# Up weights of five expert pairs parted into a rounded part and a rest, and multiplied as three fp32r products

## The chip, the cores and the metric

The kernel runs on the 8 cores of one Trainium2 chip, one batch row (128 tokens by 256 features) on each, with no exchange between them. The time is device microseconds of the slowest core. A core has TensorE (PE), VectorE (DVE), ScalarE (ACT), GpSimd (POOL) and SyncE (SP), which meet by semaphores; in this kernel all DMAs are issued by SP.

## The reference

Two layers, each a cross attention and a feed forward with a residual. The change touches the last part only, the mixture of experts:

```python
logits = jnp.einsum('ed,btd->bte', gate_w, x)
scores = jax.nn.sigmoid(logits) + gate_b
weights, indices = jax.lax.top_k(scores, 4)             # 16 experts, hidden size 176
shared_out = jax.nn.silu(x @ w1_shared) * (x @ w3_shared) @ w2_shared
h1 = jnp.einsum('btd,edc->btec', x, w1_routed)
h2 = jnp.einsum('btd,edc->btec', x, w3_routed)
h3 = jax.nn.silu(h1 * h2)
experts_out = jnp.einsum('btec,ecd->bted', h3, w2_routed)
routed_out = jnp.einsum('bted,bte->btd', experts_out, router_probs)
x = x + jnp.tanh(g_ffn[1]) * (shared_out + routed_out)
```

Before it come a gated long convolution (x1), a feed forward with ternary weights (x2) and an attention of 32 heads (x3). All is computed in f32, or in parts that keep about its precision.

## The kernel before

The stages follow each other on TensorE: the convolution's products (mix, gather), the ternary feed forward (line 881 up, line 921 down), the attention (lines 981, 992), and from 43.7 us the experts. The ternary stage already parts its activations in two fp32r numbers, a rounded one (xh1) and the rest (xl1), and multiplies both with the ternary weights, which fp32r holds exactly.

The 16 experts are taken as 8 pairs, 352 hidden columns together; step 8 is the shared expert (STEPS is 9). SP loads the weights of pair c into wpair[c] with one DMA each (the loop at line 353), in the order 0 to 7 and then the shared ones. For each step c:

- `up(c)` on TensorE (line 1020; its matmuls are line 1033): for w = 0 and 1 (w1 and w3) and both halves of the 256 features, x (xr3, as stationary operand) times 352 columns of wpair[c] in f32, into two PSUM banks that two steps share. up(c) waits for pr of c - 2 (line 1028), up(2) also for th (line 1030).
- `first(c)`: ScalarE copies the w = 0 half (line 501), VectorE multiplies it by the other half from PSUM into pr (line 767). `second(c)`: ScalarE's Silu into sg (line 507), VectorE times prob into gg (line 777). The transposes on TensorE (line 1047) turn 128 columns of gg at a time, ScalarE copies them into gt (`third`, line 517), and `down(c)` (line 1057) accumulates.
- TensorE's order is written out at line 1062: up(i), down(i - 3), transposes(i - 2), so that up(0), up(1), up(2) come first, then the transposes of pair 0, up(3), down(0), and so on.
- Ahead of the first gg, VectorE chooses the experts (`choose`, line 780): sc, top, take, rep, mask, mask, then pr of pair 0 (`first(0)`, line 790), tsum, its reciprocal, prob. Each of these small instructions waits for the one before (`link`).
- x of this stage is x3 normalized: x3 (line 747), xc (line 557), two transposes, xr3 half by ScalarE (line 490) and half by VectorE (line 750); ScalarE's sum of squares (line 492), then var on VectorE, and the reciprocal root on GpSimd, `rsqrt(3, 3)` (line 397, recorded as line 371), rs3h and rs3sq on VectorE.

GpSimd does little: constants, memsets, the diagonal (lines 375 and 381), one difference of the keys (line 395), three reciprocal roots. It has nothing to do between 30.6 and 44.2 us and nothing after 44.8.

TensorE's `keep_warm` products (line 817) fill its waits in the earlier stages; there is none among the ups, downs and transposes.

Of the kernel before, what the change touches and what calls it, by code (L numbers as in the profile page):

```python
# [19 lines left out]
P = 128  # L20
CORES = 8
D = 256
# [45 lines left out]
SHARED = PAIRS  # L68
STEPS = PAIRS + 1

LN_EPS, RMS_EPS = 1e-5, 1e-6
# [20 lines left out]
def build(nc, x_in, ctx_in, vt_in, pack, ssm, w1, w3, w2, wkv_in, small_in, shared_in, pairs_in, out):  # L92
    stack = ExitStack()
    with stack:
# [125 lines left out]
        pvT = place("pvT", VT * P)  # L220
        gg_s = place("gg_s", SDB * P)
        at = plan["at"]
        plan["at"] = ffn_at
# [7 lines left out]
        g_s = place("g_s", SDB * P).rearrange("p (j t) -> p j t", j=SDB)  # L231
        assert plan["at"] <= at
        plan["at"] = at
# [81 lines left out]
        gg_ready, ggT_done, gt_done, mdown_done = sem("gg_ready"), sem("ggT_done"), sem("gt_done"), sem("mdown_done")  # L315
        o_ready, g_pad = sem("o_ready"), sem("g_pad")
        chain = sem("dve_chain")

        def half_of(w, h):

            n = (WUP, WUP, HB * D)[w] // 2
            return slice(h * n, (h + 1) * n)

        block = stack.enter_context(nc.Block())
# [35 lines left out]
        def _(pool):  # L360
# [27 lines left out]
            for r in range(VS):  # L388
# [6 lines left out]
            nc.gpsimd.tensor_tensor(kst[:, :, 2, :].bitcast(F32R), kraw.rearrange("p (h d) -> p h d", d=AD), kst[:, :, 0, :],  # L395
                                    ALU.subtract).then_inc(klo_done, 1)
            rsqrt(3, 3)

        @block.scalar
        def _(act):  # L400
# [90 lines left out]
            act.wait_ge(xc_ready, 4)  # L491
            nc.scalar.activation(xsq, xc[3], ACT.Square, accum_out=ssq).then_inc(ssq_done, 1)

            def first(c):
# [26 lines left out]
            nc.scalar.activation(th, gate_at, ACT.Tanh, scale=rs3h).then_inc(th_ready, 1)  # L521
            second(0)
            for c in range(1, STEPS + 2):
                if c == SHARED:
                    third(c - 2)
                if c < STEPS:
                    first(c)
                if c >= 2 and c != SHARED:
                    third(c - 2)
                if c < SHARED:  # L530
                    second(c)

        @block.vector
        def _(dve):
# [219 lines left out]
            nc.vector.tensor_scalar(rs3h, rstd[3], 0.5, None, ALU.mult)  # L754
            nc.vector.tensor_scalar(rs3sq, rstd[3], rstd[3], None, ALU.mult).then_inc(rs3_ready, 1)

            def first(c):
# [22 lines left out]
            def choose():  # L780

                dve.wait_ge(th_ready, 1)
                s = sc[:, 0:NE]
                link(nc.vector.scalar_tensor_tensor(s, th, 0.5, bias_half, ALU.mult, ALU.add))
                link(nc.vector.max(top, sc))
                link(nc.vector.tensor_copy(take[:, 0:TOPK], top[:, 0:TOPK]))
                link(nc.vector.match_replace(rep, take, sc, TAKEN))
                link(nc.vector.tensor_tensor(mask, rep[:, 0:NE], s, ALU.not_equal))
                link(nc.vector.tensor_tensor(mask, mask, s, ALU.mult))
                first(0)  # L790
                link(nc.vector.tensor_reduce(tsum, top[:, 0:TOPK], AX.X, ALU.add))
                link(nc.vector.reciprocal(tsum, tsum))
                nc.vector.tensor_scalar(prob, mask, tsum, None, ALU.mult).then_inc(prob_ready, 1)
# [12 lines left out]
        def _(pe):  # L806
# [213 lines left out]
            def up(c):  # L1020
                if c == SHARED:
                    pe.wait_ge(s_shared, 16)
                    terms = [[(xr3[:, k, :], wshared[:, (w * KD + k) * HE:(w * KD + k + 1) * HE]) for k in range(KD)] for w in range(2)]
                else:
                    pe.wait_ge(s_pair[c], 16)
# [120 lines left out]
```

## Time and profile before

| what | value |
|---|---|
| median of 3 runs | 81.74 us (81.74 to 91.38) |
| the profiled execution, its own time | 81.75 us |
| its span on the slowest core | 80.0 us (cores 79.4 to 80.0) |
| busy: TensorE, VectorE, ScalarE, GpSimd | 72.2, 42.2, 39.2, 6.9 us |
| one DMA of a pair's weights (six of the eight), of the shared ones | 1088 KB, 608 KB |

The span goes from the first to the last instruction of the slowest core; the profiled execution's own time is 1.75 us longer. Busy time leaves out waits and the issuing of DMAs. PEld is TensorE's load of the stationary operand, which overlaps its products. An f32 product is recorded as two matmuls, an fp32r product as one. L12 is line 12 of the kernel before. In the rows, "idle before <- X" names what ended an engine's idle time.

### The profile page before, as it was taken

Reading aid. Unit: us, or ns where it says so; the run is one execution under the profiler, and the core shown is the slowest. Engines: PE = TensorE matmul, PEld = TensorE weight load, DVE = VectorE, ACT = ScalarE, POOL = GpSimd, SP = SyncE. Lnnn points to the kernel's source line nnn. Section 1 sums busy time; section 2 is a strip of 40 time slices with the busy share of each in tenths; the row PEclk is TensorE's granted clock in tenths of the full one; section 3 lists DMA queues with packets and bytes.
Section 4 is the critical chain, followed back from the end, with each engine's and each line's share of the span. In section 5 each row is a group of like instructions: output and inputs, shape, how many; then the busy total and the mean of one; then the engine's idle time right before and its main releaser. Section 6 shows DMA issues by size and latency. Waiting matters only on the chain.

```text
span 80.0 us, 1446 instructions; the slowest of 8 cores (79.4 to 80.0 us)
## 1 busy us (share of the span) xinstructions
PE 72.2 (90%) x527; PEld 56.0 (70%) x527; DVE 42.2 (53%) x133; ACT 39.2 (49%) x89; POOL 6.9 (9%) x25
## 2 busy tenths in 40 slices
PE   4999799999899696689997999999999999999960
PEld 4978675999699466555485666667777777798830
DVE  0334978999995788994265286531505051322020
ACT  6268444885579355559963306544242424272200
POOL 6052700040000003000000200000000000000000
DMA  0979899999999999999998300000000000000001
GB/s 19 139 255 318 274 291 276 326 337 342 349 346 309 344 346 307 358 338 335 340 340 286 154 10 0 0 0 0 0 0 8 0 0 0 0 0 0 0 0 66
DMA packets 3462, 13.62 MB, mean 170 GB/s; under 512 B 384, under 2 KB 1024, under 8 KB 2688
## 3 DMA queue, kind: packets, MB, share of 16 engines
q1 hardware_dynamic: 3456, 13.54, 52.6%
q8 instruction: 4, 0.07, 0.3%
q14 instruction: 2, 0.02, 0.1%
HBM read 13.41 MB, written 0.13 MB: 169 GB/s over the span
## 4 chain that ended last, share of the span: by engine, by line
PE 79%; DVE 15%; issue 2%; ACT 1%; DVEq 0%
PE ps L1033 26%; PE ps L1057 13%; PE ps L817 7%; PE ps L881 6%; PE ps L825 5%; PE ps L992 4%; PE ps L831 3%; PE ps L1047 3%; PE ps L921 3%; PE ps L981 2%; DVE tapped L562 2%; DVE queries L723 2%; PE ps L840 2%; PE ps L947 1%; PE ps L917 1%
## 5 line engine op out<-in xcount | busy, mean ns | idle before, releaser
L1033 PE MATMUL ps<-wpair,xr 128*128 128x352 f32 (+1 forms) x64 | 20.1, 462 | 0.2 <-DVE xr L750 0.2
L1033 PEld LDWEIGHTS ps<-wpair,xr 128*128 128x128 f32 x64 | 11.7, 190 | 5.9 <-DVE xr L750 0.3
L817 PE MATMUL ps<-ones 128*128 128x128 f32 x74 | 12.2, 317 | 1.1 <-DVE ones L565 1.1
L817 PEld LDWEIGHTS ps<-ones 128*128 128x128 f32 x74 | 10.9, 225 | 1.5 <-DVE ones L565 1.1
L1057 PE MATMUL ps<-wpair,gt 128*128 128x256 f32 x44 | 10.8, 379 | 0.0
L517 ACT COPY gt<-ps 128x384 f32<-128x384 f32 (+1 forms) x8 | 3.6, 450 | 13.2 <-PE ps L1047 13.2
L777 DVE TENSOR_TENSOR gg<-sg,prob 128x352 f32<-128x352 f32 x8 | 4.2, 525 | 10.5 <-ACT sg L507 10.4
L1057 PEld LDWEIGHTS ps<-wpair,gt 128*128 128x128 f32 x44 | 8.2, 190 | 1.8
L562 DVE TENSOR_TENSOR tapped<-ps,toe 128x512 f32<-128x512 f32 (+5 forms) x11 | 5.8, 586 | 2.3 <-PE ps L825 2.3
L767 DVE TENSOR_TENSOR pr<-ps,s 128x352 f32<-128x352 f32 x8 | 4.2, 525 | 5.3 <-PE ps L1033 5.2
L419 ACT ACTIVATE tern<-wf 128x682 fp32r<-128x682 f32 (+1 forms) x6 | 4.8, 794 | 3.9 <-DMA wf<-in_w 3.9
L507 ACT ACTIVATE sg<-pr,rs3sq 128x352 f32<-128x352 f32 x8 | 4.7, 589 | 2.7 <-DVE pr L767 2.6
L486 ACT ACTIVATE pexp<-ps 128x512 f32<-128x512 f32 x8 | 4.5, 598 | 1.3 <-PE ps L981 1.0
L501 ACT COPY s<-ps 128x352 f32<-128x352 f32 x8 | 3.6, 450 | 2.5 <-PE ps L1033 2.5
L825 PE MATMUL ps<-xc,keys 32*128 32x256 f32 (+7 forms) x64 | 3.7, 380 | 0.5 <-DVE tapped L562 0.5
L825 PEld LDWEIGHTS ps<-xc,keys 32*128 32x128 f32 x64 | 3.1, 234 | 1.2 <-DVE tapped L562 0.7
L1047 PE MATMUL ps<-pk,gg 128*128 128x128 f32 x22 | 3.5, 273 | 0.0
L371 POOL TENSOR_TENSOR rstd<-var,nhalf 128x1 f32<-128x1 f32 x3 | 2.0, 676 | 17.4 <-DVE var L752 13.6
L1047 PEld LDWEIGHTS ps<-pk,gg 128*128 128x128 f32 x22 | 2.8, 140 | 0.9 <-issue 0.2
L992 PE MATMUL ps<-pexp,vz 128*32 128x128 f32 x64 | 3.4, 285 | 0.0
L981 PE MATMUL ps<-queries,kT 64*128 64x256 f32 x16 | 2.8, 368 | 0.4 <-DVE queries L723 0.4
L803 DVE SCALAR_TENSOR_TENSOR x<-ps,tgate,x 128x256 f32<-128x256 f32 x1 | 0.5, 484 | 4.7 <-PE ps L1057 4.7
(165 smaller groups left out, 104.4 us busy)
## 6 DMA issues: line engine op xcount, KB each, us to landing
wpair<-in_pairs SPq DMA_DIRECT2D x6, 1088.0 KB, 25.3
wf<-in_w SPq DMA_DIRECT2D x4, 341.0 KB, 7.1
wpair<-in_pairs SPq DMA_DIRECT2D x1, 976.0 KB, 14.7
wpair<-in_pairs SPq DMA_DIRECT2D x1, 960.0 KB, 25.1
wf<-in_w SPq DMA_DIRECT2D x2, 384.0 KB, 10.4
ctxp<-in_wkv SPq DMA_DIRECT2D x1, 640.0 KB, 11.9
wshared<-in_shared SPq DMA_DIRECT2D x1, 608.0 KB, 30.8
toe<-in_ssm SPq DMA_DIRECT2D x2, 256.0 KB, 4.5
```

The lines of the kernel that those rows point to most:

```text
L419: nc.scalar.activation(tern[w][:, half_of(w, h)], wraw_f[w][:, half_of(w, h)], ACT.Abs, accum_out=asum[:, w, h:h + 1]).then_inc(abs_done, 1)
L486: nc.scalar.activation(pexp[p % PBUF], score_banks(p), ACT.Exp, scale=float(AD) ** -0.5).then_inc(exp_done, 1)
L507: nc.scalar.activation(sg[c % 2], pr[c % 2], ACT.Silu, scale=rs3sq).then_inc(sg_done, 1)
L562: nc.vector.tensor_tensor(tapped[:, g0:g1, OFF[b]:OFF[b] + SPAN[b]], ps[:, bank + g0:bank + g1, at:at + SPAN[b]], toe[:, g0:g1, 0:SPAN[b]] ...
L817: nc.tensor.matmul(ps[:, bank, 0:cols].rearrange("p (r n) -> p r n", n=P), ones, ones.unsqueeze(1).broadcast_to([P, cols // P, P]), start= ...
L825: last = nc.tensor.matmul(ps[:, PART_BANK[part] + i, at:at + SPAN[b]], keys[rows, b].rearrange("p a s -> p (a s)"), xc[0][rows, SB * b:D], ...
L881: last = nc.tensor.matmul(ps[:, 2 * i + w, 0:c1 - c0], x_part[:, k, :], masks[:, k, c0:c1], start=first, stop=final)
L981: last = nc.tensor.matmul(score_banks(p)[:, r], kT[tile, p, :], queries[tile, p], start=True, stop=True, tile_position=(2 * 32 * r, 0), sk ...
L992: last = nc.tensor.matmul(pv_at[p // VS][32 * c:32 * (c + 1)], vz[:, 4 * p + c, :], pexp[p % PBUF][:, c // 2, c % 2, :], start=p % VS == 0 ...
L1033: last = nc.tensor.matmul(hbank(c, w)[:, 0:b.shape[-1]], a, b, start=n == 0, stop=n == len(terms[w]) - 1)
L1047: last = nc.tensor.transpose(gbank(c)[:, j * P:(j + 1) * P], src[:, at:at + P], ident)
L1057: last = nc.tensor.matmul(moe_acc, a, b, start=c == 0 and n == 0, stop=c == STEPS - 1 and n == len(terms) - 1, skip_group_check=True)
```

## The change

For pairs 1, 3, 5, 6 and 7 the up weights (1408 columns) are parted on the chip: whi is the weight rounded to fp32r, wlo is the weight less whi, also as fp32r. x is parted likewise into xh3 and xl3. `up(c)` of such a pair waits for wlo and xl3 and does, for each w and each half of the features, the products xh3 times whi, xh3 times wlo and xl3 times whi, in fp32r: twelve for a pair in place of four in f32. The product of the two rests is left out.

Who does what, always in halves of 704 columns:

- GpSimd: whi of pairs 1 and 3 by copies (`high`), and wlo of all five by differences (`rest`). Pair 1 comes after the eighth queries product of the attention, ahead of the reciprocal root of x3; the rest after that root: both halves of whi and then of wlo for pair 3, then wlo of pairs 5, 6, 7, each half as ScalarE has rounded it.
- ScalarE: xh3 after the sum of squares; whi of pair 5, one half before its copy of up(0), one after sg of pair 0; then one half each at the end of the steps c = 1 to 4, for pairs 6 and 7.
- VectorE: xl3, ahead of the choice of the experts. In the choice, pr of pair 0 moves ahead of the two mask instructions.
- There are three sets of buffers for whi and wlo; pair 6 uses that of pair 1 and pair 7 that of pair 3, after their ups. Two sets lie in new places behind, one over a region that the attention has used. DMAs and their order are unchanged.

```diff
--- before.py
+++ after.py
@@ -67,6 +67,8 @@
 
 SHARED = PAIRS
 STEPS = PAIRS + 1
+PARTED = (1, 3, 5, 6, 7)
+SETS = 3
 
 LN_EPS, RMS_EPS = 1e-5, 1e-6
 ROUND = 1.5 * 2.0 ** 23
@@ -219,6 +221,12 @@
         t2 = tern[2].rearrange("p (j d) -> p j d", j=HB)
         pvT = place("pvT", VT * P)
         gg_s = place("gg_s", SDB * P)
+        whi, wlo = [None] * SETS, [None] * SETS
+        for i in range(2):
+            whi[i] = place(f"whi{i}", UCOLS, F32R)
+        wlo[0] = place("wlo0", UCOLS, F32R)
+        xh3 = place("xh3", D, F32R).rearrange("p (k t) -> p k t", k=KD)
+        xl3 = place("xl3", D, F32R).rearrange("p (k t) -> p k t", k=KD)
         at = plan["at"]
         plan["at"] = ffn_at
 
@@ -229,7 +237,12 @@
         gt = [place(f"gt_{i}", DB * P).rearrange("p (j t) -> p j t", j=DB) for i in range(2)]
         gg = place("gg", GG_PAIRS * C2)
         g_s = place("g_s", SDB * P).rearrange("p (j t) -> p j t", j=SDB)
-        assert plan["at"] <= at
+        wlo[1] = place("wlo1", UCOLS, F32R)
+        assert plan["at"] <= at - (VT + SDB) * P * 4 - 3 * UCOLS * 4 - 2 * D * 4 - 256
+        plan["at"] = later
+        whi[2] = place("whi2", UCOLS, F32R)
+        wlo[2] = place("wlo2", UCOLS, F32R)
+        assert plan["at"] <= ffn_at
         plan["at"] = at
 
         def up_at(c, w, k):
@@ -314,12 +327,20 @@
         mup_done, s1_done, pr_done, sg_done = sem("mup_done"), sem("s1_done"), sem("pr_done"), sem("sg_done")
         gg_ready, ggT_done, gt_done, mdown_done = sem("gg_ready"), sem("ggT_done"), sem("gt_done"), sem("mdown_done")
         o_ready, g_pad = sem("o_ready"), sem("g_pad")
+        whi_pool, whi_act, wlo_done = sem("whi_pool"), sem("whi_act"), sem("wlo_done")
+        xh3_done, xl3_done = sem("xh3_done"), sem("xl3_done")
         chain = sem("dve_chain")
 
         def half_of(w, h):
 
             n = (WUP, WUP, HB * D)[w] // 2
             return slice(h * n, (h + 1) * n)
+
+        def turn_of(c):
+            return PARTED.index(c)
+
+        def column_half(w):
+            return slice(w * KD * C2, (w + 1) * KD * C2)
 
         block = stack.enter_context(nc.Block())
 
@@ -394,7 +415,33 @@
             pool.wait_ge(khi_done, 1)
             nc.gpsimd.tensor_tensor(kst[:, :, 2, :].bitcast(F32R), kraw.rearrange("p (h d) -> p h d", d=AD), kst[:, :, 0, :],
                                     ALU.subtract).then_inc(klo_done, 1)
+
+            def high(c):
+                pool.wait_ge(s_pair[c], 16)
+                for w in range(2):
+                    h = column_half(w)
+                    nc.gpsimd.tensor_copy(whi[turn_of(c)][:, h], wpair[c][:, h]).then_inc(whi_pool, 1)
+
+            def rest(c, w):
+                h = column_half(w)
+                nc.gpsimd.tensor_tensor(wlo[turn_of(c) % SETS][:, h], wpair[c][:, h], whi[turn_of(c) % SETS][:, h].bitcast(F32),
+                                        ALU.subtract).then_inc(wlo_done, 1)
+
+            pool.wait_ge(qT_taken, GRP)
+            high(1)
+            pool.wait_ge(whi_pool, 2)
+            rest(1, 0)
+            rest(1, 1)
             rsqrt(3, 3)
+            high(3)
+            pool.wait_ge(whi_pool, 4)
+            rest(3, 0)
+            rest(3, 1)
+            for n, c in enumerate((5, 6, 7)):
+                pool.wait_ge(s_pair[c], 16)
+                for w in range(2):
+                    pool.wait_ge(whi_act, 2 * n + w + 1)
+                    rest(c, w)
 
         @block.scalar
         def _(act):
@@ -490,6 +537,18 @@
             nc.scalar.copy(xr3[:, 0, :], ps[:, LN3_BANKS[0], 0:P]).then_inc(xr3_done, 1)
             act.wait_ge(xc_ready, 4)
             nc.scalar.activation(xsq, xc[3], ACT.Square, accum_out=ssq).then_inc(ssq_done, 1)
+            act.wait_ge(xr3_done, KD)
+            nc.scalar.copy(xh3, xr3).then_inc(xh3_done, 1)
+
+            def rounded(c, w):
+                act.wait_ge(s_pair[c], 16)
+                if turn_of(c) >= SETS:
+                    act.wait_ge(mup_done, 2 * PARTED[turn_of(c) - SETS] + 2)
+                h = column_half(w)
+                nc.scalar.copy(whi[turn_of(c) % SETS][:, h], wpair[c][:, h]).then_inc(whi_act, 1)
+
+            act.wait_ge(pv_done, PIECES_A)
+            rounded(5, 0)
 
             def first(c):
                 act.wait_ge(mup_done, 2 * c + 1)
@@ -520,6 +579,7 @@
             act.wait_ge(rs3_ready, 1)
             nc.scalar.activation(th, gate_at, ACT.Tanh, scale=rs3h).then_inc(th_ready, 1)
             second(0)
+            rounded(5, 1)
             for c in range(1, STEPS + 2):
                 if c == SHARED:
                     third(c - 2)
@@ -529,6 +589,10 @@
                     third(c - 2)
                 if c < SHARED:
                     second(c)
+                if c in (1, 2):
+                    rounded(6, c - 1)
+                elif c in (3, 4):
+                    rounded(7, c - 3)
 
         @block.vector
         def _(dve):
@@ -753,6 +817,8 @@
             dve.wait_ge(rstd_ready, 3)
             nc.vector.tensor_scalar(rs3h, rstd[3], 0.5, None, ALU.mult)
             nc.vector.tensor_scalar(rs3sq, rstd[3], rstd[3], None, ALU.mult).then_inc(rs3_ready, 1)
+            dve.wait_ge(xh3_done, 1)
+            nc.vector.tensor_tensor(xl3, xr3, xh3.bitcast(F32), ALU.subtract).then_inc(xl3_done, 1)
 
             def first(c):
                 dve.wait_ge(s1_done, c + 1)
@@ -785,9 +851,9 @@
                 link(nc.vector.max(top, sc))
                 link(nc.vector.tensor_copy(take[:, 0:TOPK], top[:, 0:TOPK]))
                 link(nc.vector.match_replace(rep, take, sc, TAKEN))
+                first(0)
                 link(nc.vector.tensor_tensor(mask, rep[:, 0:NE], s, ALU.not_equal))
                 link(nc.vector.tensor_tensor(mask, mask, s, ALU.mult))
-                first(0)
                 link(nc.vector.tensor_reduce(tsum, top[:, 0:TOPK], AX.X, ALU.add))
                 link(nc.vector.reciprocal(tsum, tsum))
                 nc.vector.tensor_scalar(prob, mask, tsum, None, ALU.mult).then_inc(prob_ready, 1)
@@ -1021,6 +1087,12 @@
                 if c == SHARED:
                     pe.wait_ge(s_shared, 16)
                     terms = [[(xr3[:, k, :], wshared[:, (w * KD + k) * HE:(w * KD + k + 1) * HE]) for k in range(KD)] for w in range(2)]
+                elif c in PARTED:
+                    pe.wait_ge(xl3_done, 1)
+                    pe.wait_ge(wlo_done, 2 * turn_of(c) + 2)
+                    high, low = whi[turn_of(c) % SETS], wlo[turn_of(c) % SETS]
+                    terms = [[(x[:, k, :], weights[:, up_at(c, w, k)]) for k in range(KD)
+                              for x, weights in ((xh3, high), (xh3, low), (xl3, high))] for w in range(2)]
                 else:
                     pe.wait_ge(s_pair[c], 16)
                     terms = [[(xr3[:, k, :], wpair[c][:, up_at(c, w, k)]) for k in range(KD)] for w in range(2)]
```

## Rows read from the trace of the kernel before

**Rows 1.** The page of the profile: its head, busy times, and the chain that ended last by engine.

```profile
span 80.0 us, 1446 instructions; the slowest of 8 cores (79.4 to 80.0 us)
PE 72.2 (90%) x527; PEld 56.0 (70%) x527; DVE 42.2 (53%) x133; ACT 39.2 (49%) x89; POOL 6.9 (9%) x25
...
PE 79%; DVE 15%; issue 2%; ACT 1%; DVEq 0%
```

**Rows 2.** The chain that ended last, in order of time: start us, us, what.

```profile
16.19 2.63 PE ps L881 x16
...
43.72 7.42 PE ps L1033 x24
...
51.36 2.37 PE ps L1033 x8
...
57.29 1.29 PE ps L1057 x6
```

**Rows 3.** Timeline of TensorE's ternary stage: start us, us, engine, line, operation.

```profile
16.45 0.48 PE L881 MATMUL ps<-lower,xh 128*128 128x384 f32 x2
...
18.01 0.49 PE L881 MATMUL ps<-lower,xh 128*128 128x384 f32 x2
```

**Rows 4.** Timeline of ScalarE.

```profile
8.50 0.77 ACT L419 ACTIVATE tern<-wf 128x682 fp32r<-128x682 f32 x1 [0.45 <-DMA wf<-in_w]
...
43.75 0.19 ACT L492 ACTIVATION_READ_ACCUMULATOR xsq<-xc 128x1 f32 x1
45.26 0.45 ACT L501 COPY s<-ps 128x352 f32<-128x352 f32 x1 [1.32 <-PE ps L1033]
...
58.95 0.48 ACT L517 COPY gt<-ps 128x384 f32<-128x384 f32 x1 [2.35 <-PE ps L1047]
```

**Rows 5.** The page's slices of 2 us: what the DMA engines moved, in GB/s.

```profile
GB/s 19 139 255 318 274 291 276 326 337 342 349 346 309 344 346 307 358 338 335 340 340 286 154 10 0 0 0 0 0 0 8 0 0 0 0 0 0 0 0 66
```

**Rows 6.** Timeline of GpSimd (POOL): three two-input operations, a memset, the reciprocal root.

```profile
4.70 0.40 POOL L375 TENSOR_TENSOR diag<-ctxm 128x128 f32<-128x128 f32 x1
...
7.54 0.32 POOL L381 TENSOR_TENSOR toe<-toe,diag 128x64 f32<-128x64 f32 x1 [1.47 <-DMA toe<-in_ssm]
...
8.30 0.95 POOL L385 MEMSET vz<- 128x1024 f32 x1
...
29.91 0.73 POOL L395 TENSOR_TENSOR kst<-kraw,kst 128x256 fp32r<-128x256 f32 x1 [12.61 <-ACT kst L460]
44.20 0.55 POOL L371 TENSOR_TENSOR rstd<-var,nhalf 128x1 f32<-128x1 f32 x1 [13.57 <-DVE var L752]
```

**Rows 7.** Timeline of VectorE: the queries products.

```profile
33.78 2.74 DVE L723 TENSOR_TENSOR queries<-ps,pk 128x256 fp32r<-128x256 f32 x8
```

**Rows 8.** Timeline of VectorE: x3, one mask and gg of pair 0.

```profile
41.96 0.48 DVE L747 SCALAR_TENSOR_TENSOR x<-att,tgate,x 128x256 f32<-128x256 f32 x1
...
46.83 0.17 DVE L788 TENSOR_TENSOR mask<-rep,sc 128x16 f32<-128x16 f32 x1
...
48.43 0.53 DVE L777 TENSOR_TENSOR gg<-sg,prob 128x352 f32<-128x352 f32 x1
```

**Rows 9.** Timeline of VectorE: four one-input instructions.

```profile
4.77 0.48 DVE L574 TENSOR_SCALAR xc<-x,mv,rstd 128x256 f32<-128x256 f32 x1 [0.55 <-POOL rstd L371]
...
24.67 0.18 DVE L677 TENSOR_SCALAR nrv<-nss 128x32 f32<-128x32 f32 x1
...
29.98 0.69 DVE L697 TENSOR_SCALAR nrv<-nss,qeps 128x32 f32<-128x32 f32 x1
...
42.49 0.35 DVE L557 TENSOR_SCALAR xc<-x,xsum 128x256 f32<-128x256 f32 x1
```

**Rows 10.** Timeline of core 7, VectorE and GpSimd.

```profile
4.45 0.29 DVE L570 TENSOR_TENSOR keys<-ctxm 128x128 f32<-128x128 f32 x1 [0.82 <-DMA ctxm<-in_ctx]
...
4.49 0.50 POOL L375 TENSOR_TENSOR diag<-ctxm 128x128 f32<-128x128 f32 x1 [0.16 <-DMA ctxm<-in_ctx]
```

**Rows 11.** One window over the expert stage: busy us of each engine, granted clock, DMA share, GB/s.

```profile
43.72:77.20 33.48, 33.45 (x144) 24.64 (x144) 10.74 (x30) 12.25 (x29) 0.55 (x1) 1.00 0.03 13
```

## The prediction

> **What bounds the kernel now.** I read the page's head first [rows 1]: TensorE is busy for 90% of an 80.0 us span, GpSimd for 9%. The chain that ended last says the same with more force: 79% of it is TensorE and 15% VectorE [rows 1]. Then I read that chain in order of time for the expert stage [rows 2]. From 43.72 us to the end it is TensorE with no gap: the ups of three pairs in one piece (24 matmuls, 7.42 us), two transposes, the fourth up (8 matmuls, 2.37 us), then a down (up to 1.29 us). So in this stage whatever shortens TensorE shortens the kernel, as long as nothing makes it wait. The reader should see in the same rows how little is behind it at the start: up(3) begins at 51.36, and it needs pr of pair 1, while the transposes before it need gg of pair 0.
>
> **What the change takes away.** An up in f32 is four products of 352 columns, recorded as eight matmuls, 2.37 us [rows 2]. With parted weights it is twelve fp32r products. The trace has fp32r products in the ternary stage: ten of them, 384 and 298 columns in turn, from 16.45 to 18.01 us, 0.312 us for two with 682 columns [rows 3]. For 704 columns that is 0.32 us, so 0.16 us for one and 1.92 us for twelve. The gain is 0.45 us for a pair, 2.25 us for five pairs. Over the longer stretch of that stage in the chain (16 in 2.63 us, [rows 2]) it would be 0.34 for a pair.
>
> **ScalarE.** It rounds pairs 5, 6 and 7 in six copies of 704 columns. The nearest row is 682 columns into fp32r at 0.77 us [rows 4], so 0.8 us each, and xh3 (256 columns) about 0.4. xh3 and the first copy stand between xsq (ends 43.94) and the copy of up(0) at 45.26 [rows 4]: 43.95 + 0.4 + 0.8 = 45.15, just hidden, if pair 5 has landed. After pair 5 only pairs 6 and 7 and the shared weights follow, 1088 + 1088 + 608 KB or 2.85 MB. The last slices of the DMA row, back from 46 us, add up to 2.9 MB at 36 us [rows 5], so it has landed. The other copies fall in the idle time before gt (2.35 us in each step, [rows 4]) and cost nothing; without that cover each would cost up to 0.8.
>
> **GpSimd.** For pairs 1 and 3 it does two copies (704 columns), for all five pairs two differences. Two-input work of 64 columns took it 0.32 us, of 128 0.40, a difference of 256 into fp32r 0.73 [rows 6]. From 64 to 256 that is 2.1 ns a column, so 1.68 us for 704; from 128 to 256 it is 2.6 ns, so 1.88. I take 1.75. No row shows a copy on GpSimd: a memset of 1024 columns took 0.95 [rows 6], in proportion 0.65 for 704, as the lower end; a difference (1.75) is the upper. I take 0.85, near the memset, since both move one stream. The Trainium skill has prices of its own (GPSIMD Engine Reference, section 3.1 and the engine selection table): 4497 ns for a two-input operation of 2048 elements, an estimate of 1.55 us for 704, and one-input work near line rate. By these the sum below would be some 1.2 us milder (two copies of 0.65, four differences of 1.55), 83.1.
>
> Pair 1: GpSimd starts when the last queries product ends (33.78 + 2.74 = 36.52, [rows 7]), works 2 x 0.85 + 2 x 1.75 = 5.2 us and is done at 41.85, ahead of x3 on VectorE at 41.96 and of its own reciprocal root (44.20 to 44.75). So pair 1 costs nothing, by 0.1 us. With the copy at its upper end it would be done at 43.6 and x3 would be 1.6 us late.
>
> **The step that decides: pair 3 beside the choice of the experts.** From 44.75 GpSimd is busy without a pause (pair 3, then pair 5, whose first half ScalarE has already rounded). At the same time VectorE works through a string of small instructions, each waiting for the one before: xl3, sc, top, take, rep, pr(0), mask, mask, tsum, its reciprocal, prob, gg(0), pr(1), most of them as short as the mask (0.17 us), gg 0.53 and pr as long [rows 8]. The trace shows what happens when such an instruction meets a GpSimd one. L697 (128x32) took 0.69 us, where its twin L677 took 0.18; it was issued at 29.98, when the GpSimd difference of 29.91 to 30.64 was running, and ended with it. L574 took 0.48 beside L375 (4.70 to 5.10), L557, the same width, 0.35 with GpSimd idle [rows 9]. VectorE was held to the end of the GpSimd instruction, not slowed in proportion. These are one-input instructions. For two inputs in SBUF there is one meeting, on core 7: L375 was issued beside L570 (4.45 to 4.74) and took 0.50 in place of 0.40, as if it began to read when L570 ended [rows 10]. So I bound the hold of sc, the masks, xl3 and gg from below by nothing and from above by a whole GpSimd instruction, and take the upper end, since the core 7 rows are nearest. The Trainium skill says the same (SBUF — State Buffer, section Who interferes with whom): a VectorE instruction with two SBUF inputs, or in a two-port mode, and a GpSimd instruction that reads SBUF exclude each other for a whole instruction. By that rule mask and gg are held too; the trace agrees for L697 and L574.
>
> With holds, and the two engines taking turns (H = 0.85, R = 1.75):
> H 44.75 to 45.60; xl3 to 46.00. H to 46.85; sc to 47.00. R to 48.75; take to 48.90, rep and pr(0) (free of the port, one operand in PSUM) to 49.80. R from 48.90 to 50.65; mask to 50.80. R to 52.55; second mask to 52.70, tsum and reciprocal to 53.1. R (pair 5's second half, rounded by ScalarE at 51.3 after sg(0)) from 52.70 to 54.45; prob to 54.65. gg(0) to 55.20, pr(1) to 55.70.
> TensorE: up(2) waits for pr(0) and starts at 49.85, not at 48.1 (43.72 + 2.47 + 1.92); the transposes wait for gg(0) at 55.2; up(3) starts at 55.75 instead of 51.36: 4.4 us late, in which the gain of pair 1 is swallowed. If VectorE is not served in turn but after two GpSimd instructions, the order changes, but gg(0) comes at 54.7, because the last difference of pair 5 then waits for ScalarE, and ScalarE for pr(0).
>
> After that nothing is late. Differences of pair 6 and 7 need four times 1.75 = 7.0 us and ScalarE's copies; up(6) comes 10.7 us after up(3): steps of 3.1, 4.0 and 3.6, each an up (1.92, or 2.37 for pair 4), a down (1.29, or two thirds of it where four products do) and the transposes (0.3). gg may be held 1.75 us in a step, but its transposes come 2 us later or more. Moving first(0) ahead of the masks brings pr(0) forward by two mask instructions and, with holds, by 3 us: without it up(2) would wait too.
>
> **Sum.** Profiled execution 81.75 us (span 80.0 and 1.75 around it; the median of the runs shown is 81.74). Late start of up(3) +4.4, four pairs after it -4 x 0.45 = -1.8: 84.35, so I say **84.3 us** (3% slower). GpSimd at its lower ends (0.65, 1.68) takes 2 x 0.2 + 4 x 0.07 = 0.7 off: 83.6. At R = 1.88 it is 84.9, and with H at 1.1 also 0.4 later at x3: 85.8. With H at 1.75, 87.7.
>
> **Rivals.**
> Rival 1, no hold that matters: for it speaks that no row shows a two-input instruction of VectorE held by GpSimd, and that most of the string are tiny. Against it, L697 was tiny too. Then pair 3 is ready at 44.75 + 5.2 = 49.95, before up(3) wants it at 50.8 (48.1 + 2.37 and the transposes), and all five gains count: 81.75 - 2.25 = 79.5. Faster.
> Rival 2, only one-input instructions are held (take, prob): for it, those alone are shown held by the end of GpSimd's. take waits 0.1 us for the second copy, prob from 48.4 to 50.1, gg(0) ends at 50.9 and up(3) starts at 51.45 in place of 51.36: 81.75 + 0.1 - 1.8 = 80.05; with H at 1.1, 80.7, and if a third difference slips in ahead of prob, 81.9. I say 80.4, no change.
> Rival 3, TensorE's clock: the granted clock is 1.00 in every stretch of this stage [rows 11], with TensorE busy throughout. The holds leave it idle for 3 us at 52.2. If the clock then fell to the lower level, 1.2 GHz, for the next step (up 1.9, down 0.9, transposes 0.3), it would add 3.1: 87.4. It decides from a pause on, and only where my forecast is right.
> Rival 4, on the same side, GpSimd much slower than its rows (copy as a difference and more): up(3) and x3 late, 86 to 88.
>
> **Chances.** Forecast 0.45, rival 1 0.20, rival 2 0.20, rival 3 0.07, rival 4 0.08. The range reaches from rival 1, 79.5, to 86.5, above the forecast's own (83.2 to 86.0), and leaves out most of rivals 3 and 4. About 2% is what a measurement of this kernel can tell from no change: slower by more than that (over 83.4) nearly all of forecast, 3 and 4 but for the mild ends: 0.51; faster (under 80.1) rival 1 and the edge of rival 2: 0.23; within, the rest: 0.26.
>
> **What the changed profile would show.** Right: parted ups at 1.9 us in one piece; copies near 0.85 and differences near 1.75 on GpSimd; in the choice, mask and prob busy for 1 to 2 us each and gg(0) past 54 us; TensorE idle before the transposes of pair 0. Wrong: the masks at 0.17 us beside a running difference (rival 1 or 2); the copies over 1.5 us, or x3 held (rival 4); matmuls of doubled length after a pause (rival 3); or up(3) waiting for wlo and not for pr, which would make GpSimd's own pace the bound.

## The result, and the profile after

The changed kernel takes 84.8 us (4 runs, 84.77 to 85.15), 1.035 times the kernel before (95% interval 1.026 to 1.045). The profiled execution took 84.78 us against 81.75: +3.03. The kernel before itself took 81.7 us at first, 82.9 us on a second chip and 83.6 to 84.5 us on others, where some of its cores ran part of the expert stage at a granted clock of 0.81 (e12 below), while the changed kernel took 84.8 us at first and 84.9 on a chip where the kernel before took 84.5.

The page of the changed kernel, its head, busy times, TensorE's clock, and the chain by engine (before: [rows 1]):

```profile
span 83.0 us, 1518 instructions; the slowest of 8 cores (81.1 to 83.0 us)
PE 71.5 (86%) x547; PEld 58.3 (70%) x547; DVE 48.1 (58%) x134; ACT 43.1 (52%) x96; POOL 26.8 (32%) x39
...
PEclk9999999999999999999999999985799999999999
...
PE 54%; DVE 21%; DMA 11%; SPq 5%; issue 3%; ACT 3%; DVEq 0%
```

GpSimd went from 6.9 to 26.8 us busy, and in the chain VectorE's share went from 15% to 21%. The clock row has three slices below 0.9; the kernel before has none in this stage [rows 11].

The expert stage in the chain in order of time (before: [rows 2]):

```profile
53.77 0.44 PE ps L1119 x2
54.30 2.79 PE ps L1105 x12
57.09 1.71 PE ps L1129 x4
58.80 0.49 PE ps L1119 x3
59.29 2.37 PE ps L1105 x8
...
63.28 1.92 PE ps L1105 x12
```

The reader should see three things. up(3) starts at 54.30, not 51.36. Then it takes 2.79 us, down(0) 1.71 and the transposes 0.49, well above what is due (1.92, 0.86, 0.33). From 59.29 on all is as wanted: the parted ups take 1.92 to 1.94 us, the f32 one 2.37.

Why up(3) is late stands in the timeline of the choice, VectorE and GpSimd side by side (before: [rows 8]):

```profile
44.64 1.68 POOL L423 CAST whi<-wpair 128x704 fp32r<-128x704 f32 x2
...
44.91 0.78 DVE L821 TENSOR_TENSOR xl<-xr,xh 128x256 fp32r<-128x256 f32 x1
...
45.86 0.49 DVE L850 SCALAR_TENSOR_TENSOR sc<-th,bias_half 128x16 f32<-128x16 f32 x1 [0.17 <-ACT th L580]
...
46.40 6.66 POOL L427 TENSOR_TENSOR wlo<-wpair,whi 128x704 fp32r<-128x704 f32 x4
...
46.60 1.53 DVE L852 COPY take<-top 128x4 f32<-128x4 f32 x1
...
48.45 0.52 DVE L833 TENSOR_TENSOR pr<-ps,s 128x352 f32<-128x352 f32 x1
48.89 0.88 DVE L855 TENSOR_TENSOR mask<-rep,sc 128x16 f32<-128x16 f32 x1
...
49.80 1.63 DVE L856 TENSOR_TENSOR mask<-mask,sc 128x16 f32<-128x16 f32 x1
51.47 0.16 DVE L857 TENSOR_REDUCE tsum<-top 128x1 f32<-128x4 f32 x1
...
51.86 1.23 DVE L859 TENSOR_SCALAR prob<-mask,tsum 128x16 f32<-128x16 f32 x1
53.19 0.53 DVE L843 TENSOR_TENSOR gg<-sg,prob 128x352 f32<-128x352 f32 x1
```

GpSimd's four differences end at 48.07, 49.73, 51.40 and 53.06 (46.40 plus four times 1.665). take ends at 48.13, the masks at 49.77 and 51.43, prob at 53.09: each within 0.06 us of the end of a difference. The same instructions take 0.17 to 0.23 us where GpSimd is idle. Not every instruction of the string is held: pr of pair 0, with one operand in PSUM, takes its usual 0.52 us beside a running difference, and so do top, rep, tsum and its reciprocal (0.16 to 0.19 us), although their data lie in SBUF too.

The granted clock, core 1 first and then core 5 of the same execution (windows of 2 us: length, busy us of PE, PEld, DVE, ACT, POOL, granted clock, DMA):

```profile
54.00:56.00 2.00, 1.92 (x11) 1.73 (x10) 0.85 (x3) 1.81 (x4) 0.41 (x1) 0.90 0.00 0
56.00:58.00 2.00, 2.00 (x7) 1.82 (x7) 1.01 (x2) 1.68 (x4) 1.55 (x2) 0.50 0.00 0
```

```profile
54.00:56.00 2.00, 1.92 (x12) 1.71 (x13) 0.85 (x3) 1.66 (x4) 0.26 (x1) 1.00 0.00 0
56.00:58.00 2.00, 2.00 (x13) 1.75 (x13) 1.17 (x2) 1.68 (x4) 1.57 (x2) 1.00 0.00 0
```

Core 1 had the lower level (0.50, 1.2 GHz) from about 55.6 us to about 59.0, after TensorE had stood idle for 0.8 us ahead of up(2) and for 2.1 us ahead of the transposes; core 5 had the same waits and no fall. Cores 5 and 6, the two with a mean clock of 1.000, have spans of 81.4 and 81.1 us; the six at 0.978 or 0.979 have 81.8 to 83.0.

The chain of core 5 has up(3) at the full clock:

```profile
54.45 2.18 PE ps L1105 x12
```

The balance for core 1: up(3) 2.94 us late; then 4.99 us for up, down and transposes where 3.11 are due, 1.88 more. Core 5, at 1.00 throughout, needs 3.37 us for the same three, so 0.26 of the 1.88 comes with the start of up(3) after a wait, and 1.62 is the clock. Less 0.45 for pair 3 and 0.44 for each of the pairs 5, 6 and 7, that is 2.94 + 0.26 + 1.62 - 1.77 = 3.05, and the execution was 3.03 us longer.

### The profile page after: what moved, and what is told of

Read it like the earlier page. It is cut to its first block, busy times and chain, and to the rows that moved or that the text cites. A ratio compares the mean times of both kernels' runs of the same rounds, so it can differ in the third digit from the quotient of the medians.

```text
span 83.0 us, 1518 instructions; the slowest of 8 cores (81.1 to 83.0 us)
## 1 busy us (share of the span) xinstructions
PE 71.5 (86%) x547; PEld 58.3 (70%) x547; DVE 48.1 (58%) x134; ACT 43.1 (52%) x96; POOL 26.8 (32%) x39
## 4 chain that ended last, share of the span: by engine, by line
PE 54%; DVE 21%; DMA 11%; SPq 5%; issue 3%; ACT 3%; DVEq 0%
PE ps L1105 16%; PE ps L1129 14%; DMA wf<-in_w 11%; PE ps L947 5%; PE ps L1119 4%; PE ps L1058 3%; PE ps L987 3%; PE ps L1047 2%; DVE mask L856 2%; SPq L353 2%; DVE take L852 2%; DVE queries L787 2%; DVE prob L859 1%; PE ps L1013 1%; PE ps L906 1%
## 5 line engine op out<-in xcount | busy, mean ns | idle before, releaser
L427 POOL TENSOR_TENSOR wlo<-wpair,whi 128x704 fp32r<-128x704 f32 x10 | 16.7, 1688 | 7.1 <-ACT whi L548 6.9
L1129 PE MATMUL ps<-wpair,gt 128*128 128x256 f32 x44 | 11.7, 402 | 0.0
L1105 PE MATMUL ps<-wpair,xr 128*128 128x352 f32 (+1 forms) x24 | 7.8, 469 | 1.0 <-issue 0.8
L1105 PE MATMUL ps<-whi,xh 128*128 128x352 f32 x20 | 7.2, 362 | 0.1
L1105 PE MATMUL ps<-whi,xl 128*128 128x352 f32 x20 | 6.8, 340 | 0.0
L1105 PE MATMUL ps<-wlo,xh 128*128 128x352 f32 x20 | 6.7, 335 | 0.0
L1105 PEld LDWEIGHTS ps<-wpair,xr 128*128 128x128 f32 x24 | 4.3, 190 | 3.4 <-issue 1.1
L423 POOL CAST whi<-wpair 128x704 fp32r<-128x704 f32 x4 | 3.2, 820 | 6.0 <-DVE queries L787 6.0
L416 POOL TENSOR_TENSOR kst<-kraw,kst 128x256 fp32r<-128x256 f32 x1 | 0.7, 728 | 12.6 <-ACT kst L507 12.6
L548 ACT CAST whi<-wpair 128x704 fp32r<-128x704 f32 x6 | 4.6, 766 | 0.0
```

Source lines behind the costliest of these rows:

```text
L427: nc.gpsimd.tensor_tensor(wlo[turn_of(c) % SETS][:, h], wpair[c][:, h], whi[turn_of(c) % SETS][:, h].bitcast(F32), ALU.subtract).then_inc( ...
L548: nc.scalar.copy(whi[turn_of(c) % SETS][:, h], wpair[c][:, h]).then_inc(whi_act, 1)
L1105: last = nc.tensor.matmul(hbank(c, w)[:, 0:b.shape[-1]], a, b, start=n == 0, stop=n == len(terms[w]) - 1)
L1129: last = nc.tensor.matmul(moe_acc, a, b, start=c == 0 and n == 0, stop=c == STEPS - 1 and n == len(terms) - 1, skip_group_check=True)
```

## The experiments

"Changed" is the kernel after. Times are medians; a ratio is given where the comparison has an interval.

**e1_hold_only.** All of the new work, read by nobody: the parted ups are f32 products again and wait for no part. (ScalarE waits for the differences before it writes a buffer anew, which it would otherwise have had from TensorE.)

```diff
-                    pe.wait_ge(xl3_done, 1)
-                    pe.wait_ge(wlo_done, 2 * turn_of(c) + 2)
...
-                              for x, weights in ((xh3, high), (xh3, low), (xl3, high))] for w in range(2)]
+                    pe.wait_ge(s_pair[c], 16)
+                    terms = [[(xr3[:, k, :], wpair[c][:, up_at(c, w, k)]) for k in range(KD)] for w in range(2)]
```

> The changed kernel with its parted ups done again as four f32 products that wait for no part; GpSimd and ScalarE do all of their new work, which nobody reads. Theory A (GpSimd's instructions hold VectorE's in the choice): take, the masks and prob as long as in the changed kernel, up(3) at 54.3 us, and with the slower clock after the wait 81.75 + 2.9 + 1.9 = 86.5 us, slower than both kernels. Rival B (TensorE waits for the parts or for GpSimd's pace): nothing waits for them now, so 81.7 us, as before.

Measured: 86.5 us, the kernel before 82.9 on the same chip. Timeline:

```profile
49.65 1.63 DVE L857 TENSOR_TENSOR mask<-mask,sc 128x16 f32<-128x16 f32 x1
...
51.70 1.23 DVE L860 TENSOR_SCALAR prob<-mask,tsum 128x16 f32<-128x16 f32 x1
...
53.62 0.44 PE L1117 MATMUL ps<-pk,gg 128*128 128x128 f32 x2 [2.10 <-DVE gg L844]
...
54.15 3.82 PE L1103 MATMUL ps<-wpair,xr 128*128 128x352 f32 x7
```

Mask and prob are held as in the changed kernel, to the hundredth, and up(3) is as late although it waits for nothing that GpSimd makes. The time is the 86.5 us of theory A. On cores whose clock stayed at 1.00 the spans are 82.6 us and more (median 83.0), against 79.4 to 80.0 before, so the hold costs some 3 us without any fall of the clock. Theory A holds, B falls.

**e2_write_only.** As e1, with memsets in place of GpSimd's copies and differences; those for the differences write all 1408 columns each, so that they last almost as long (1.35 us). whi and wlo hold zeros or leftovers here, and nobody reads them.

```diff
-                    nc.gpsimd.tensor_copy(whi[turn_of(c)][:, h], wpair[c][:, h]).then_inc(whi_pool, 1)
+                    nc.gpsimd.memset(whi[turn_of(c)][:, h].bitcast(F32), 0.0).then_inc(whi_pool, 1)
...
-                h = column_half(w)
-                nc.gpsimd.tensor_tensor(wlo[turn_of(c) % SETS][:, h], wpair[c][:, h], whi[turn_of(c) % SETS][:, h].bitcast(F32),
-                                        ALU.subtract).then_inc(wlo_done, 1)
+                pool.wait_ge(wlo_done, 2 * turn_of(c) + w)
+                nc.gpsimd.memset(wlo[turn_of(c) % SETS].bitcast(F32), 0.0).then_inc(wlo_done, 1)
```

> As the first kernel, but every copy and difference of GpSimd is a memset: it only writes (copies 704 columns, some 0.7 us; differences 1408 columns, some 1.3 us). Theory A1 (only a GpSimd instruction that reads holds a VectorE instruction with two inputs in SBUF, while any GpSimd instruction holds a one-input one): masks 0.17 us, take and prob up to 1.2 us; up(3) at most 1 us late, 82.5 us. A2 (any GpSimd instruction holds any VectorE one with its data in SBUF): masks up to 1.2 us too, up(3) 2 us late, 84 to 85 us. B: 81.7 us.

Measured: 83.4 us, the kernel before 82.9. Timeline:

```profile
46.17 5.41 POOL L427 MEMSET wlo<- 128x1408 f32 x4
...
46.46 1.01 DVE L852 COPY take<-top 128x4 f32<-128x4 f32 x1
...
48.22 0.17 DVE L855 TENSOR_TENSOR mask<-rep,sc 128x16 f32<-128x16 f32 x1
...
48.42 0.18 DVE L856 TENSOR_TENSOR mask<-mask,sc 128x16 f32<-128x16 f32 x1
...
49.02 1.20 DVE L859 TENSOR_SCALAR prob<-mask,tsum 128x16 f32<-128x16 f32 x1
```

The memsets run without a pause from 46.17 to 51.58. take and prob, a copy and a multiplication with one input tensor, are held to their ends (1.01 and 1.20 us); both masks, two inputs, are not (0.17, 0.18). sc, also two inputs, took 0.18. That is A1. up(3) begins 7.6 us after up(0), where 51.36 - 43.72 = 7.64 us were needed before, and the cores at full clock have spans of 79.5 to 80.1 us, as before too, so the hold cost less than the 1 us allowed for; the 83.4 us come from the clock of the four cores of one die (0.98). Of the prediction's two bounds for two-input instructions, nothing and a whole GpSimd instruction, the upper one is right for differences and copies, the lower for memsets. The Trainium skill (SBUF — State Buffer, section Who interferes with whom) makes just this distinction, that an instruction with two SBUF inputs meets only a GpSimd instruction that reads; by that rule the masks are free beside a memset, and the trace agrees with 0.17 us.

**e3_fill, e5_fill8, e10_fill8_again.** The changed kernel with products of ones for TensorE in its wait, so that it does not stand idle there.

```diff
             for i in range(STEPS):
...
+                if i == 2:
+                    keep_warm(5, 18)
                 if 2 <= i < SHARED:
                     transposes(i - 2)
```

The diff is e3's, with 18 products; e5 and e10 have 8.

> The changed kernel with 18 products of ones (128 columns, 0.12 us each) for TensorE between up(2) and the transposes of pair 0, so that it does not stand idle from 51.7 to 53.8 us. Theory C (the fall of the clock after this pause is a term of its own, 1.9 us on six cores): granted clock 1.00 on all cores, up(3) at 54.3 as before the edit and 1.92 us long, 82.9 us. Rival (the clock falls whatever TensorE does there): 84.8 us.

> The changed kernel with 8 f32 products of ones before the transposes of pair 0. The 18 of the run before were recorded as 36 matmuls and took 4.18 us, 1.8 us longer than the wait, so they gave away what the clock gave back; 8 are 1.9 us, inside the wait of 2.1 us. Theory C: clock 1.00 on all cores and a ratio to the kernel before 1.9 us lower than the changed kernel's 1.035, that is 1.013. Rival (the clock is no term of its own): 1.035.

> As e5_fill8, now beside the changed kernel. Theory C: 1.5 to 1.9 us below the changed kernel, clock 1.00; so its ratio is 1.012 to 1.018 if the changed kernel's is 1.035. Rival (the chip of e5 made the difference): the same time as the changed kernel, within 0.3 us.

I had taken 0.12 us for one product; that is the time of one recorded matmul, and an f32 product is two. So e3 held the transposes up itself, until 55.95:

```profile
51.93 4.18 PE L883 MATMUL ps<-ones 128*128 128x128 f32 x36
...
55.95 0.38 PE L1119 MATMUL ps<-pk,gg 128*128 128x128 f32 x2
```

Its time, 84.8 us, is the rival's number, but not by the rival's way: the clock was 1.00 on seven cores and 0.997 on one, so it did not fall, and what it gave back the filling took. The time alone would have decided wrongly. With 8 products (1.95 us) in e10:

```profile
52.35 1.95 PE L883 MATMUL ps<-ones 128*128 128x128 f32 x16
...
54.61 0.44 PE L1119 MATMUL ps<-pk,gg 128*128 128x128 f32 x2 [0.31 <-DVE gg L843]
```

Time 83.5 us in e5 (one of its seven runs took 85.9) and in e10, where the changed kernel (e9) took 84.9 on the same chip: 1.4 us less, clock 0.998 to 1.00 on all cores. In e5 the ratio to the kernel before is 0.990 (0.987 to 0.994), which says more of that chip's kernel before (84.5 us) than of this one. The clock after the wait is a term of its own. Theory C had 1.5 to 1.9 us, of which 0.26 was never the clock: core by core, up(4) starts 13.85 us after up(0) in e10, as on core 5 of the changed kernel, and 15.3 to 15.5 on the cores whose clock fell, so the clock is worth 1.5 to 1.6. The rest is scatter of the slowest core: in the profiled e10 it began up(0) late already, at 44.48 us, where another began at 43.30 (spans 82.1 us and 80.9).

**e4_after_choice.** GpSimd begins with pair 3 when prob is there.

```diff
             rsqrt(3, 3)
+            pool.wait_ge(prob_ready, 1)
             high(3)
```

> The changed kernel with one wait more: GpSimd begins with pair 3 only when prob is there. Theory A: take and the masks at 0.17 us, prob at 48.3 us, gg(0) ends at 48.8; pair 3 is then ready at 48.3 + 1.65 + 3.35 = 53.3, and up(3) waits for it: 2.0 us late against the kernel before, less 4 x 0.45: 82.0 us, or 83.9 if the clock falls in the 2.6 us that TensorE waits. Rival B (GpSimd's pace sets up(3) in the changed kernel already): pair 3 comes 3.6 us later than there, 88 us.

Measured: 85.5 us (84.9 to 86.0), the kernel before 82.9; clock 0.979 on seven cores.

```profile
46.82 0.17 DVE L853 COPY take<-top 128x4 f32<-128x4 f32 x1
...
47.75 0.17 DVE L856 TENSOR_TENSOR mask<-rep,sc 128x16 f32<-128x16 f32 x1
...
48.89 1.11 DVE L844 TENSOR_TENSOR gg<-sg,prob 128x352 f32<-128x352 f32 x1
...
50.72 7.22 POOL L427 TENSOR_TENSOR wlo<-wpair,whi 128x704 fp32r<-128x704 f32 x4
...
51.09 1.69 DVE L844 TENSOR_TENSOR gg<-sg,prob 128x352 f32<-128x352 f32 x1 [0.66 <-ACT sg L567]
...
54.41 0.63 PE L1106 MATMUL ps<-whi,xh 128*128 128x352 f32 x1 [3.04 <-issue]
```

The choice is free (take and mask 0.17 us), as A says. But now the long gg (usually 0.53) of pairs 0 and 1 are held, 1.11 and 1.69, they hold GpSimd in turn (four differences in 7.22 us in place of 6.66), and TensorE waits for pair 3 until 54.41; then the clock falls on seven cores. I had 53.3 and 83.9 us; this core began up(0) late by 0.5 us, and the holds make the rest. Rival B had 88 us and falls. So to wait for prob does not win pair 3.

**e6_first_back.** pr of pair 0 goes back behind the masks.

```diff
-                first(0)
                 link(nc.vector.tensor_tensor(mask, rep[:, 0:NE], s, ALU.not_equal))
                 link(nc.vector.tensor_tensor(mask, mask, s, ALU.mult))
+                first(0)
```

> The changed kernel with pr of pair 0 back behind the two mask instructions, as in the kernel before. Theory A: both masks are still held, so pr(0) ends near 52.0 us in place of 49.0, up(2) starts at 52.1 and ends at 54.5; prob, free now because GpSimd waits for ScalarE and ScalarE for pr(0), comes at 52.8, gg(0) at 53.4, so up(3) starts at 54.7 in place of 54.3: 0.4 us worse, ratio 1.04. Rival (the place of pr(0) is worth what up(2) waits, 3 us): ratio 1.07.

Measured: 86.3 us, ratio 1.024 (1.020 to 1.029), with a kernel before of 84.5 on this chip; 1.4 us over the changed kernel's 84.9, which was measured on another chip where the kernel before took 84.5 too (e9).

```profile
51.25 0.52 DVE L833 TENSOR_TENSOR pr<-ps,s 128x352 f32<-128x352 f32 x1
...
51.88 5.03 PE L1105 MATMUL ps<-wpair,xr 128*128 128x352 f32 x8 [3.79 <-issue]
...
52.08 0.23 DVE L859 TENSOR_SCALAR prob<-mask,tsum 128x16 f32<-128x16 f32 x1
...
52.43 0.52 DVE L843 TENSOR_TENSOR gg<-sg,prob 128x352 f32<-128x352 f32 x1
```

pr(0) starts at 51.25, and prob and gg(0) are even earlier than in the changed kernel (52.95 against 53.73), as expected. But up(2) takes 5.03 us where the changed kernel has 2.60 in the same timeline, at a granted clock of 0.50 after a wait of 3.8 us. As times neither number was right (+0.4, +3), for moving pr(0) forward is worth 1.4 us. The cores show two parts: on the five with a mean clock of 0.979, up(4) starts 15.6 to 15.9 us after up(0), against 15.3 to 15.5 in the changed kernel, which is theory A's 0.4; on the three slowest, at 0.96, it starts after 17.0, because the lower clock lasts twice as long there (some 6.8 us against 3.4). What moving pr(0) buys is mainly that TensorE's long pause is cut in two.

**e7_no_three, e8_late_five, e11_late_five_again.** The versions that the theory asks for: GpSimd does nothing during the choice, and no pair is parted that would need it then.

```diff
-PARTED = (1, 3, 5, 6, 7)
+PARTED = (1, 5, 6, 7)
...
-            high(3)
-            pool.wait_ge(whi_pool, 4)
-            rest(3, 0)
-            rest(3, 1)
-            for n, c in enumerate((5, 6, 7)):
+            pool.wait_ge(gg_ready, 1)
+            for n, c in enumerate((5, 6, 7)):
```

The diff is e7's. In e8 and e11 the parted pairs are 1, 4, 5, 6 and 7: GpSimd's loop runs over 4 to 7 in the same place, and ScalarE rounds its part of pair 4 too.

> Pairs 1, 5, 6 and 7 parted, pair 3 left in f32; after the reciprocal root GpSimd does nothing until gg of pair 0 is there. Theory A: choice undisturbed, up(3) at 50.8 us (51.36 less 0.45, and no wait), all four gains count: 81.75 - 4 x 0.45 = 79.95, ratio 0.978, clock 1.00. Rival (the three products themselves cost TensorE more than the trace of the ternary stage says, or ScalarE's copies delay the steps): ratio 0.99 or above.

> Pairs 1, 4, 5, 6 and 7 parted (pair 4 in place of 3); ScalarE rounds all but pair 1, GpSimd begins with the differences of pair 4 only when gg of pair 0 is there. Theory A: pair 4 is ready at 48.9 + 2 x 1.68 = 52.3 us, up(4) wants it at 54.4; five gains, 81.75 - 5 x 0.45 = 79.5, ratio 0.972. Rival (GpSimd's pace, with gg holding it and being held): differences of pairs 5 to 7 come a step late, TensorE waits, ratio 0.985 or above.

> As e8_late_five, on another chip. Theory A: 5 gains of 0.44 us, 2.2 us below the kernel before, ratio 0.970 to 0.975, and 4.5 to 5 us below the changed kernel. Rival (the 0.970 belongs to the slower chip): 0.985 or above.

Measured: e7 82.3 us, ratio 0.978 (0.973 to 0.982, which reaches across a difference of 2%); e8 82.0 us, ratio 0.970 (0.965 to 0.976), the kernel before 84.5. e11: 81.8 us where the kernel before took 84.5 and the changed one 84.9. So this version is 3% faster than the kernel before on two chips, both of them chips that lower the clock of the kernel before, and faster than both kernels. The cores at full clock have spans of 77.6 to 78.2 us in e7 and 77.7 to 78.0 in e8, against 79.4 to 80.0 before; with 1.75 us around them, both are near 79.65, where 79.95 and 79.5 were expected. Timeline and chain of e8, and a later piece of the chain on its core 7, at full clock:

```profile
46.73 0.17 DVE L851 COPY take<-top 128x4 f32<-128x4 f32 x1
...
47.65 0.17 DVE L854 TENSOR_TENSOR mask<-rep,sc 128x16 f32<-128x16 f32 x1
...
49.39 10.80 POOL L427 TENSOR_TENSOR wlo<-wpair,whi 128x704 fp32r<-128x704 f32 x6 [4.27 <-DVE gg L842]
```

```profile
44.09 6.96 PE ps L1104 x28
51.05 0.22 PE ps L1118 x2
51.27 2.59 PE ps L1104 x8
```

```profile
64.87 2.18 PE ps L1104 x12
```

Nothing is held in the choice, TensorE has no pause there, and up(3) starts 7.18 us after up(0) (before: 51.36 - 43.72 = 7.64): pair 1's gain of 0.46 is kept. The four gains of e7 are all there: from the start of up(0) to the last instruction on VectorE (its start) a core at full clock takes 31.70 us, against 33.48 before. But the fifth pair of e8 brings almost nothing, 31.65: its last parted up, up(7), waits for the second difference of pair 7, which GpSimd ends at 64.77 because ScalarE rounded that half only at 63.01, and the late start (0.09 us, then 2.18 us for 1.93) costs most of the 0.44 us. So the rival of e8, GpSimd's pace, is at work in one step. On cores 4 and 5, at 0.81 until 67 us, TensorE comes later and up(7) does not wait.

e11 missed one number: I had expected 4.5 to 5 us less than the changed kernel, and it is 3.1, because its slowest cores have a mean clock of 0.962 to 0.964. On cores at full clock the spans are 77.1 to 78.4 us (median 77.9) against 80.9 to 81.1 (e9), some 3 less, about what the hold costs; the cores of e9 whose clock fell (82.4 to 83.1) are some 5 us above.

**e9_changed_again, e12_before.** The changed kernel and the kernel before as they are, to see why the times of the latter moved.

> The changed kernel as it is, beside the next two on one chip, since the kernel before read 82.9 us on one chip and 84.5 on another. Theory A + C: ratio 1.035 as at first (hold 2.9, clock 1.9, less the gains of three pairs and what pair 3 keeps), clock about 0.98 on most cores.

> The kernel before, submitted itself so that its clock by core is on record: it read 81.7 us at first, then 82.9, 84.5 and 84.5 us, while the changed kernel stayed at 84.8 to 84.9 us. Theory D (TensorE's granted clock of the kernel before falls below 1.00 on the chips with the longer times, while the changed kernel, with its pauses, is at full clock where it works): a mean clock of 0.96 to 0.98 on the cores of a run of 83 us or more, and 1.00 in a run of 81.7. Rival (something else is slower there, such as the DMAs ahead of the first products): clock 1.00 and the expert stage 33.5 us long in the slower runs too.

e9: 84.91 us, clock 0.977 to 0.979 on seven cores, all as at first; but the kernel before took 84.45 beside it, so the ratio is 1.005 and not 1.035. e12: 83.6 us (83.0 to 84.5). Windows of the profiled execution, core 0 and core 2:

```profile
52.00:55.00 3.00, 3.00 (x13) 2.12 (x12) 0.59 (x2) 0.70 (x3) 0.00 (x0) 0.82 0.00 0
```

```profile
52.00:55.00 3.00, 3.00 (x15) 2.21 (x14) 1.05 (x2) 0.88 (x3) 0.00 (x0) 1.00 0.00 0
```

Core 0 ran from 52 to 67 us at 0.81, as did core 1, cores 4 to 7 for 7 to 9 us from 49 to 51 on, cores 2 and 3 at 1.00 throughout; those two have spans of 79.7 and 79.9 us, the six others, with a mean clock of 0.965 to 0.983, 80.8 to 82.7. Theory D holds for the kernel before. The profiled executions of the changed kernel show no stretch at 0.81. The other runs share the pattern: none at 0.81 where TensorE waits in the choice (e1, e4, e6) or fills that wait with products of ones (e3, e5, e10), some on four cores or more where it works through (e2, e7, e8, e11, e12), except for the kernel before at first, which was at 1.00. Why is open; that the wait as such spares it is not shown, since the runs with the filled one have none either. So on these chips part of what the changed kernel loses is made up by what the kernel before loses to 0.81. The Trainium skill (TensorE: Matmul & The Clock Gate, Part 1) tells of a limiter at 13/16 of the clock, 0.81, that takes a whole die once three of its cores are densely busy; here all four cores of one die had it, but of the other only two, for 15 us, and the measurement decides.

## Why the prediction was right, and where it was not

The number (84.3, measured 84.8) is right, and the mechanism is the forecast one: e1 shows the hold, with the fall of the clock that follows it, making the loss without any parted product, e7 and e8 show the gain standing when it is avoided. But its sum has two errors that cancel, a late start that is 1.5 us too large and a step after it that is 1.9 us too small, and that it came within 0.5 us of the time is luck.

- Gain of a pair: forecast 0.45 us, measured 0.43 to 0.45 (1.92 to 1.94 against 2.37). Right.
- GpSimd: copies forecast 0.85 and measured 0.77 (0.97 for the one beside xl3), differences 1.75 and 1.69. Pair 1 was done at 41.42, ahead of x3 at 41.90, and x3 took its usual 0.48. Right (the 41.85 of the text should read 41.72, which is 36.52 + 5.2).
- ScalarE: 0.77 us a copy, hidden ahead of the copy of up(0), which started at 45.20. Right.
- The hold: forecast for take, the masks and prob alike, and so it was; rep, pr(0), tsum and the reciprocal were taken as free, and were. **The failed step is the turn-taking.** I let GpSimd wait for VectorE's short instruction after every difference. It does not: four differences took 6.66 us, 1.665 each, back to back, and the short instruction passes within 0.06 us of a difference's end. Only xl3, 256 columns, held it, for 0.2 us. So the instructions end earlier than forecast, xl3 by 0.3 us, take by 0.8, the masks by 1.0 and 1.3, prob by 1.6, of which the size of the four differences (1.665 for 1.75) makes 0.35. up(3) is 2.9 us late and not 4.4: a term too large by 1.5 us.
- The clock: left at 1.00 in the sum, and given 0.07 as rival 3. It fell on six of eight cores and cost core 1 1.62 us (rival 3 had 3.1, from a whole step at half speed; the low stretch lasted 3.4 us). With the 0.26 us of the start after the wait, which the sum left out too, that is a term too small by 1.9 us, and a chance that was far too low for a wait of 3 us that stood in the forecast's own working.
- What pr(0) ahead of the masks is worth: I said 3 us for pr(0); that is nearly so (48.45 against 51.25), but its effect on the end is 1.4 us (e6), and comes for the most part by way of the clock.
- Rival 1 (no hold) and rival 2 (one-input only) fall with the masks' 0.88 and 1.63 us. Rival 4 falls with the copies' 0.82. Of rival 3 the mechanism came true, together with the forecast's own, at half its price.
- "After that nothing is late": right, the steps of pairs 5 to 7 have no wait.

## What to carry to other kernels

An idle GpSimd is not free to use: before giving it long instructions, list what VectorE does at that time, and count each short copy, each operation with a scalar and each one with two inputs in SBUF, in a dependent string, as up to one whole GpSimd instruction. pr, which reads PSUM, passed here, as did top, rep, the small sum and the reciprocal. Put the long work where VectorE reads PSUM or does nothing, as pair 1 and e8 do. When a change makes TensorE wait, as for the 2.1 us here, price the clock after the wait as a term of its own. And read the clock by core before comparing times of two chips.

## What the runs showed of the hardware that I had not expected

- A GpSimd memset holds a copy or an operation with a scalar on VectorE (take 1.01 us, prob 1.20) but not one with two inputs (masks 0.17, e2). Neither a memset nor a difference holds the small sum or the reciprocal, which have one input too (0.16 us).
- Back-to-back GpSimd instructions are not slowed by the short VectorE ones that pass between them (1.665 us each); by gg, 352 columns, they are (7.22 us for four, e4).
- After a wait of 2.1 us the clock fell to 0.50 on six cores of eight and stayed at 1.00 on two, with the same wait (after); after 3.04 us on seven (e4); after 3.8 us on all eight of the profiled execution, with one core at a mean of 1.00 in another (e6).
- The kernel before, with no pause in TensorE's work, ran up to 15 us at a granted clock of 0.81 on some cores and not on others, two of them on the same die (e12).
